# A recommender tower on one core: the rows of two chunks ride in the unused partitions of the other chunks' gathers

## The diff under test

Every gather's 11 partitions beyond the 117 now fetch rows of two chunks, those at places 14 and 21, that have no gathers of their own. The last chunk has eight columns of one run (39 rows) in place of four of two. 11 chunks' surplus rows make up the 117 rows of place 14, four more the 39 rows of place 21. ScalarE stores the 11 rows of each of these 15 chunks to DRAM (`extra`) ahead of its copies of that chunk, and at places 11 and 17 loads the collected rows into a buffer `xe`, from which spill, direct loads and transposes of the two chunks read. The gathers of a chunk wait also for the store from their slot. The indices' base is now loaded per column.

```diff
@@ -37,11 +37,20 @@
 DIRECT = {0: RS, 4: RS - 1}
 
 
-NS = [8] * 21 + [4]
-RUNS = [3] * 21 + [2]
+
+NS = [8] * 22
+RUNS = [3] * 21 + [1]
 CHUNKS = len(NS)
 N_MAX = max(NS)
-COL0 = [sum(NS[:c]) for c in range(CHUNKS + 1)]
+EXTRA = [14, 21]
+PLAIN = [c for c in range(CHUNKS) if c not in EXTRA]
+OVER = P - X3
+EXTRA_ROW0 = [sum(RUNS[c] * F for c in EXTRA[:k]) for k in range(len(EXTRA) + 1)]
+
+SOURCES = [-(-r // OVER) for r in EXTRA_ROW0]
+
+COLLECT = [11, 17]
+COL0 = [sum(NS[p] for p in PLAIN if p < c) for c in range(CHUNKS + 1)]
 B0 = [sum(n * r for n, r in zip(NS[:c], RUNS[:c])) for c in range(CHUNKS + 1)]
 COLS = [n * r * D for n, r in zip(NS, RUNS)]
 C_MAX = max(COLS)
...
@@ -69,7 +78,11 @@
 
 
 def batch_of(c, r, n):
-    return B0[c] + (r if r < RUNS[c] else 0) * NS[c] + n
+    return B0[c] + r * NS[c] + n
+
+
+def rows_of(c):
+    return RUNS[c] * F
 
 
 def field(a, i, o):
...
@@ -86,18 +99,22 @@
 LOADS = [sum(len(shifted(a, o)) for o in range(DIRECT[a])) if a in DIRECT else 1 for a in range(OPERANDS)]
 
 
-def fill_up(rows):
-    return np.concatenate([rows, rows[0:P - X3]])
-
-
-def gather_order(ids):
-
-    out = np.zeros((F, RS, COL0[-1]), ids.dtype)
-    for c in range(CHUNKS):
-        for r in range(RS):
+def gather_order():
+
+    fields, batches = np.zeros((2, P, COL0[-1]), np.int32)
+    for q, c in enumerate(PLAIN):
+        for row in range(P):
+            own, s = row, OVER * q + row - X3
+            source = c
+            if row >= X3:
+                own = row - X3
+                for k, extra in enumerate(EXTRA):
+                    if EXTRA_ROW0[k] <= s < EXTRA_ROW0[k + 1]:
+                        source, own = extra, s - EXTRA_ROW0[k]
             for n in range(NS[c]):
-                out[:, r, COL0[c] + n] = ids[batch_of(c, r, n)]
-    return fill_up(out.reshape(X3, COL0[-1]))
+                fields[row, COL0[c] + n] = own // RUNS[source]
+                batches[row, COL0[c] + n] = batch_of(source, own % RUNS[source], n)
+    return fields, batches
 
 
 def by_products(w1):
...
@@ -146,9 +163,10 @@
         ps_f = ctx.enter_context(nc.psum_tensor("ps_f", [P, 2, 512], F32))
 
         ids_sb = sb("ids_sb", [P, COL0[-1]], I32)
-        base_sb = sb("base_sb", [P, 1], I32)
+        base_sb = sb("base_sb", [P, COL0[-1]], I32)
         idx = sb("idx", [P, COL0[-1]], I32)
         xg = sb("xg", [P, XG_SLOTS, N_MAX * D])
+        xe = sb("xe", [X3, len(EXTRA), N_MAX * D])
         ops = sb("ops", [X3, 2, OPERANDS, C_MAX])
         z = sb("z", [X3, Z_SLOTS, C_MAX])
         h_sb = sb("h_sb", [P, 2, C_MAX // 2])
...
@@ -178,6 +196,7 @@
         ids_loaded = sem("ids_loaded")
         idx_made = sem("idx_made")
         gathered = [sem(f"gathered{c}") for c in range(CHUNKS)]
+        stored = [sem(f"stored{q}") for q in range(SOURCES[-1])]
         spilled = sem("spilled")
         loaded = [[sem(f"loaded{a}_{par}") for par in range(2)] for a in range(OPERANDS)]
         ident_loaded = sem("ident_loaded")
...
@@ -216,8 +235,19 @@
         LAST = CHUNKS - 1
         SPILL_CHUNK = 2 * X3 * N_MAX * D
 
+        GATHERS = [1 if c in EXTRA else NS[c] for c in range(CHUNKS)]
+
+        def fields_of(c):
+
+            if c in EXTRA:
+                return xe[0:rows_of(c), EXTRA.index(c), :]
+            return xg[0:rows_of(c), PLAIN.index(c) % XG_SLOTS, :]
+
+        def extra_rows(r0, r1):
+            return bass.AP(extra.tensor, r0 * N_MAX * D, [[N_MAX * D, r1 - r0], [1, N_MAX * D]])
+
         def x_row(c):
-            return RS * NS[c] * D
+            return COLS[c]
 
         def operand_rows(c, a):
 
...
@@ -225,15 +255,15 @@
                            [[x_row(c), F], [STEP[a] * x_row(c), RS], [1, COLS[c]]])
 
         def direct_rows(c, a, o, i0, i1):
-            return ops[RS * i0 + o:RS * (i1 - 1) + o + 1:RS, c % 2, a, 0:RS * NS[c] * D]
+            return ops[RS * i0 + o:RS * (i1 - 1) + o + 1:RS, c % 2, a, 0:COLS[c]]
 
         def spill_copy(c, copy):
             n = NS[c] * D
-            return bass.AP(spill.tensor, c * SPILL_CHUNK + copy * X3 * n, [[n, X3], [1, n]])
+            return bass.AP(spill.tensor, c * SPILL_CHUNK + copy * rows_of(c) * n, [[n, rows_of(c)], [1, n]])
 
         def x_parts(c):
 
-            return ps_x[:, 0:WINDOWS[c] * X3].rearrange("p (w f r) -> p r w f", w=WINDOWS[c], r=RS)[:, 0:RUNS[c]]
+            return ps_x[:, 0:WINDOWS[c] * rows_of(c)].rearrange("p (w f r) -> p r w f", w=WINDOWS[c], r=RUNS[c])
 
         def top1_half(m):
 
...
@@ -255,9 +285,9 @@
             sp.dma_start(ids_sb[:], ids).then_inc(ids_loaded, 16)
             sp.dma_start(base_sb[:], base).then_inc(ids_loaded, 16)
             for c in range(CHUNKS):
-                sp.wait_ge(gathered[c], 16 * NS[c])
+                sp.wait_ge(gathered[c], GATHERS[c] * 16)
                 for copy in range(2):
-                    sp.dma_start(spill_copy(c, copy), xg[0:X3, c % XG_SLOTS, 0:NS[c] * D]).then_inc(spilled, 16)
+                    sp.dma_start(spill_copy(c, copy), fields_of(c)).then_inc(spilled, 16)
                 if c >= 2:
                     sp.wait_ge(z_made, 2 * TILES * (c - 1))
                 if c == 0:
...
@@ -266,7 +296,7 @@
                     for o in range(DIRECT[a]):
                         for i0, i1, f in shifted(a, o):
                             sp.dma_start(direct_rows(c, a, o, i0, i1),
-                                         xg[RS * f:RS * (f + i1 - i0), c % XG_SLOTS, 0:NS[c] * D]
+                                         fields_of(c)[RUNS[c] * f:RUNS[c] * (f + i1 - i0)]
                                          ).then_inc(loaded[a][c % 2], 16)
                 sp.wait_ge(spilled, 32 * (c + 1))
                 for a in range(OPERANDS):
...
@@ -282,14 +312,16 @@
         @block.gpsimd
         def _(gp):
             gp.wait_ge(idx_made, 1)
-            for c in range(CHUNKS):
-                if c >= XG_SLOTS:
-                    gp.wait_ge(spilled, 32 * (c - XG_SLOTS + 1))
-                    gp.wait_ge(x_turned, c - XG_SLOTS + 1)
+            for q, c in enumerate(PLAIN):
+                if q >= XG_SLOTS:
+                    gp.wait_ge(spilled, 32 * (PLAIN[q - XG_SLOTS] + 1))
+                    gp.wait_ge(x_turned, PLAIN[q - XG_SLOTS] + 1)
+                    if q - XG_SLOTS < SOURCES[-1]:
+                        gp.wait_ge(stored[q - XG_SLOTS], 16)
                 for n in range(NS[c]):
                     at = COL0[c] + n
                     gp.indirect_dma_start(
-                        out=xg[:, c % XG_SLOTS, n * D:(n + 1) * D], out_offset=None, in_=table,
+                        out=xg[:, q % XG_SLOTS, n * D:(n + 1) * D], out_offset=None, in_=table,
                         in_offset=bass.IndirectOffsetOnAxis(ap=idx[:, at:at + 1].bitcast(U32), axis=0),
                     ).then_inc(gathered[c], 16)
 
...
@@ -313,12 +345,12 @@
                 mm.then_inc(h_turned, 1)
 
             def turn_x(c):
-                pe.wait_ge(gathered[c], 16 * NS[c])
+                pe.wait_ge(gathered[c], GATHERS[c] * 16)
                 if c > 0:
                     pe.wait_ge(x_copied, c)
                 for w in range(WINDOWS[c]):
-                    mm = pe.transpose(ps_x[:, w * X3:(w + 1) * X3], xg[0:X3, c % XG_SLOTS, w * P:(w + 1) * P],
-                                      id32[0:X3, 0:X3])
+                    n = rows_of(c)
+                    mm = pe.transpose(ps_x[:, w * n:(w + 1) * n], fields_of(c)[:, w * P:(w + 1) * P], id32[0:n, 0:n])
                 mm.then_inc(x_turned, 1)
 
             def gram(c, k):
...
@@ -505,6 +537,17 @@
             act.dma_start(bias2[:], b2_in).then_inc(top_loaded, 16)
             act.wait_ge(zeros_made, 1)
             for c in range(CHUNKS):
+                if c in COLLECT:
+                    k = COLLECT.index(c)
+                    for q in range(SOURCES[k + 1]):
+                        act.wait_ge(stored[q], 16)
+                    act.dma_start(fields_of(EXTRA[k]), extra_rows(EXTRA_ROW0[k], EXTRA_ROW0[k + 1])
+                                  ).then_inc(gathered[EXTRA[k]], 16)
+                if c in PLAIN and PLAIN.index(c) < SOURCES[-1]:
+                    q = PLAIN.index(c)
+                    act.wait_ge(gathered[c], GATHERS[c] * 16)
+                    act.dma_start(extra_rows(OVER * q, OVER * (q + 1)), xg[X3:P, q % XG_SLOTS, :]
+                                  ).then_inc(stored[q], 16)
                 copy_h(c)
                 if c > 0:
                     for k in range(BANKS[c - 1]):
...
@@ -548,7 +591,7 @@
                 op.then_inc(x_copied, 1)
 
             dv.wait_ge(ids_loaded, 32)
-            dv.tensor_tensor(idx[:], ids_sb[:], base_sb[:, 0:1].to_broadcast([P, COL0[-1]]),
+            dv.tensor_tensor(idx[:], ids_sb[:], base_sb[:],
                              ALU.add).then_inc(idx_made, 1)
             dv.memset(ops[:, :, OPERANDS - 1, :], 0.0).then_inc(thirds_cleared, 1)
             dv.memset(xdiag[:], 0.0)
...
@@ -614,8 +658,9 @@
```

(10 more changed lines are left out.)

## The computation

```python
e = jnp.stack([tbl_0[ids[:, 0]], ..., tbl_38[ids[:, 38]]], axis=1)      # [512, 39, 32]
def _cin_layer(h0, h, W):                                                # W: [F0 * Fi, 128]
    Wr = W.reshape(F0, Fi, K)
    return jnp.einsum('bid,bjd,ijk->bkd', h0, h, Wr)
conv1 = _cin_layer(x, x, W1)
hidden1, final1 = conv1[:, :64, :], conv1[:, 64:, :]
conv2 = _cin_layer(x, hidden1, W2)
z = jnp.sum(jnp.concatenate([final1, conv2], axis=1), axis=2)
h = jnp.concatenate([z, dense_ctx], axis=1)
h = jnp.maximum(h @ W_top1 + b_top1, 0.0)
h = jnp.maximum(h @ W_top2 + b_top2, 0.0)
y = h @ W_top3
```

## Baseline

| | |
|---|---|
| time, median of 3 runs (lowest, highest) | 284.58 us (282.08, 286.87) |
| the profiled execution's own time, its span | 284.48 us, 282.6 us |
| TensorE (PE) busy | 232.9 us (82%) |
| VectorE (DVE) busy | 168.5 us (60%) |
| ScalarE (ACT) busy | 155.7 us (55%) |
| GpSimd (POOL) busy, 172 gathers | 176.6 us (62%) |
| chain that ended last, share of the span | PE 27%, DMA 24%, POOL 19%, SyncE's queue 15% |

### Its profile

One profiled execution on the slowest core, in us unless ns is written; L12 is line 12 of the kernel. 1 busy time (PEld: TensorE's weight loads), 2 busy tenths in 40 slices (PEclk: granted clock), 3 DMA queues, 4 the chain that ended last, 5 costly groups with the idle time before them and its releaser, 6 DMA issues.

```text
span 282.6 us, 4325 instructions
## 1 busy us (share of the span) xinstructions
PE 232.9 (82%) x1475; PEld 148.6 (53%) x1475; DVE 168.5 (60%) x334; ACT 155.7 (55%) x343; POOL 176.6 (62%) x176
## 2 busy tenths in 40 slices
PE   0004969968979999997989999998979799999596
PEld 0001425334545685664645785772644657757485
DVE  2782656728746756738846738647736398754401
ACT  0000054690786765973984764964883819578301
POOL 2777777777777777777777777777777770000000
PEclk9999999995999999997999999999999999999799
DMA  7936576567665765668665665667664677410000
GB/s 217 372 94 193 148 226 176 150 175 236 195 204 159 222 202 161 192 158 252 189 208 163 201 201 160 199 164 240 196 186 142 195 215 241 141 52 0 2 0 3
DMA packets 36336, 48.27 MB, mean 171 GB/s; under 512 B 6563, under 2 KB 28174, under 8 KB 36186
## 3 DMA queue, kind: packets, MB, share of 16 engines
q1 hardware_dynamic: 29110, 41.14, 46.7%
q0 software_dynamic: 5504, 2.83, 6.6%
q10 hardware_dynamic: 1700, 4.03, 4.1%
HBM read 29.94 MB, written 5.15 MB: 124 GB/s over the span
## 4 chain that ended last, share of the span: by engine, by line
PE 27%; DMA 24%; POOL 19%; SPq 15%; issue 8%; DVE 4%; ACT 2%; POOLq 0%; DVEq 0%
POOL xg L291 19%; DMA ops<-spill 15%; PE ps_h L302 12%; SPq L268 11%; PE ps_f L340 5%; PE ps_g L334 4%; DMA xg<-table_in,idx 4%; DMA spill<-xg 4%; PE ps_f L347 3%; SPq L274 3%; DVE z L539 2%; DMA base_sb<-base_in 1%; SPq L260 1%; ACT gram_g L454 1%; ACT gram_g L455 1%
## 5 line engine op out<-in xcount | busy, mean ns | idle before, releaser
L291 POOL DMA_INDIRECT xg<-table_in,idx x172 | 176.4, 1025 | 56.9 <-issue 51.5
L539 DVE TENSOR_TENSOR z<-ops 117x384 f32<-117x384 f32 (+1 forms) x308 | 146.6, 541 | 85.1 <-DMA ops<-spill 57.2
L302 PE MATMUL ps_h<-z,w_pair 117*64 117x384 f32 (+1 forms) x616 | 132.8, 516 | 40.5 <-DVE z L539 40.4
L302 PEld LDWEIGHTS ps_h<-z,w_pair 117*64 117x64 f32 x616 | 54.8, 142 | 107.9 <-DVE z L539 60.0
L436 ACT COPY h_sb<-ps_h 128x384 f32<-128x384 f32 (+1 forms) x22 | 10.3, 469 | 59.4 <-PE ps_h L302 59.2
L334 PE MATMUL ps_g<-xdiag,hx 128*103 128x156 f32 x256 | 39.3, 303 | 3.6 <-DVE xdiag L547 2.2
L334 PEld LDWEIGHTS ps_g<-xdiag,hx 128*103 128x103 f32 x256 | 33.7, 169 | 16.2 <-issue 10.2
L454 ACT COPY gram_g<-ps_g 64x240 f32<-64x240 f32 (+1 forms) x43 | 24.9, 579 | 13.3 <-PE ps_g L334 12.8
L449 ACT COPY xdiag<-ps_x 32x234 f32<-32x234 f32 x84 | 29.2, 347 | 0.7
L455 ACT COPY gram_g<-ps_g 64x228 f32<-64x228 f32 (+1 forms) x43 | 23.9, 556 | 0.5
L457 ACT COPY gram_x<-ps_g 39x240 f32<-39x240 f32 x38 | 22.0, 578 | 0.4
(11 more groups left out here) (64 smaller groups left out, 89.7 us busy)
## 6 DMA issues: line engine op xcount, KB each, us to landing
ops<-spill SPq DMA_DIRECT2D x63, 351.0 KB
ops<-xg SPq DMA_DIRECT2D x84, 117.0 KB
spill<-xg SPq DMA_DIRECT2D x42, 117.0 KB
xg<-table_in,idx POOLq DMA_INDIRECT x172, 3.2
ops<-xg SPq DMA_DIRECT2D x21, 96.0 KB
w_c<-w_c_in ACTq DMA_DIRECT2D x1, 1280.0 KB, 7.3
w_t<-w_t_in ACTq DMA_DIRECT2D x2, 512.0 KB, 9.1
w_f<-w_f_in ACTq DMA_DIRECT2D x1, 640.0 KB, 8.8
```

What stands on the lines that cost most here:

```text
L291: gp.indirect_dma_start(out=xg[:, c % XG_SLOTS, n * D:(n + 1) * D], out_offset=None, in_=table, in_offset=bass.IndirectOffsetOnAxis(ap=idx ...
L302: mm = pe.matmul(ps_h[s * J:(s + 1) * J, c % 2, 0:half], w_pair[:, t, :], z[:, (TILES * c + t) % Z_SLOTS, s * half:(s + 1) * half], start= ...
L539: dv.tensor_tensor(z[:, k % Z_SLOTS, cols], ops[:, c % 2, a, cols], ops[:, c % 2, b, cols], ALU.mult).then_inc(z_made, 1)
```

## Measured

Faster: a run takes 2.6% less time than it did.

The kernel after takes 275.96 us, the median of 4 runs (273.7 to 276.55); the kernel before took 283.64 us beside it (4 runs, 282.08 to 286.87). The ratio is 0.9743, with a 95% interval of 0.9692 to 0.9794: some 7.5 us faster. The forecast was 280 us with a range down to 276.5 us: the direction was right, and the gain was about half again the 4.9 us of the forecast's sum.

What follows compares the result with a forecast made beforehand. GpSimd's gathers, SyncE's spills and loads, and TensorE were taken to run at nearly the same pace, TensorE nearly full. Gain 4.9 - 1 + 1.5 - 0.5 = 4.9 us; forecast 280 us, 8 times in 10 between 276.5 and 284.

Steps and rivals of the forecast that it cites:

- the 4.9 us of the forecast's sum: Whole predicted gain: 4.9 us idle returned, less 1 us kept, plus 1.5 us faster products, less 0.5 us for added transfers.
- the tail: End of the kernel: the last chunk keeps its 256 columns, so no gain was claimed there.
- TensorE's idle time in front of its product matmuls: Between 190 and 245 us, TensorE's products idled 4.9 us for DVE's z; earlier rows would give this back.
- 1 us for what would remain: Part of the 4.9 us idle, about 1 us, still held by SyncE's cadence of 8.75 us and DVE.
- that is what earlier rows give back: Claim that rows arriving sooner at places 15 to 20 return TensorE's 4.9 us of idle, less about 1 us.
- 1.5 us more for stretched products: TensorE's product blocks shrink from 5.42 to 4.67 us, 0.75 us a chunk, in perhaps two of six chunks.
- most of the 10.3 us by which the rows come sooner is off the path: Places 15 to 20: rows arrive 10.3 us sooner, but most of it gains nothing, TensorE being nearly full.
- ScalarE's stores, estimated at 0.5 us: Cost of 15 small stores and two collecting loads issued by ScalarE ahead of a copy that waits for TensorE: 0.5 us.
- the strongest way to the other side: ScalarE's issues delay each chunk's copies about 0.8 us, partly reaching TensorE, and SyncE keeps its pace: time near 286 us.

## Review

### Why the direction was right and the size too small

**The cause.** The kernel is faster because the rows of places 15 to 20 arrive eight gathers sooner, and for no other reason that the runs show. With eight gathers that nobody reads put back between places 13 and 15 and four at the end, all else as in the new kernel, the time was 284.32 us, ratio 0.9997 to the kernel before; with the same twelve put back behind the last gather it was 276.57 us, ratio 0.9728. The kernel after has 0.9743. So the number of gathers costs nothing that these runs resolve; it is the rows that wait behind them that count. In the profile, SyncE's spill store of place 18 starts at 201.32 us in place of 212.31 us, and its queue no longer stands still for rows: in front of the spills of places 15 to 18 it did so for 10.9 us together before, and for 0.2 us after.

**The four gathers of the last place.** The prediction put the gain at places 15 to 20 and gave the tail nothing. That was right: with the last place alone freed of its gathers the kernel took 284.51 us (ratio 1.0025), with place 14 alone 276.5 us (0.974).

**The idle time that comes back.** The prediction took TensorE's idle time in front of its product matmuls, 4.9 us, and took off 1 us for what would remain, a gain of 3.9 us. Over the same six places of work TensorE's idle time went from 4.9 to 1.5 us, a gain of 3.4 us. This term was about right; none of the 1.5 us left is a wait for `z`, all of it is for ScalarE's `hx`.

**The step that failed: "that is what earlier rows give back", with 1.5 us more for stretched products.** The prediction said that most of the 10.3 us by which the rows come sooner is off the path, since TensorE is nearly full, and gave the stretched products two places of six. The six places became 10.6 us shorter (67.3 to 56.7 us). It had read TensorE as full by its busy time, and the busy time held most of the wait. For the same 168 product matmuls of six places it fell from 35.7 to 28.4 us, 7.3 us in place of 1.5 us, with the granted clock at 1.00 in both. A place's 28 records ran off in 4.67 us where every `z` lay ready, and 20 of them took 5.08 us where VectorE made them one by one. The prediction saw one such pair (5.42 and 4.67 us), called it 0.75 us a place, and guessed two places; but a place whose products come in pieces loses more than a whole stretched block shows. The row that it took the 4.9 us idle from held the other part too: 140 products, 30.4 us busy, where five places at 4.67 us would be 23.4 us, so 7.0 us of waiting counted as busy. The rows of TensorE for one place show how it comes about: start us, us, of the products of place 18 in the kernel before.

```profile
223.17 1.51 PE L302 MATMUL ps_h<-z,w_pair 117*64 117x384 f32 x8
226.25 5.08 PE L302 MATMUL ps_h<-z,w_pair 117*64 117x384 f32 x20 [1.57 <-DVE z L539]
```

From 223.17 to 231.33 us are 8.2 us for work of 4.67 us; only 1.57 us of the difference is listed as idle. The weight loads' waits for `z` in the six places, 17.5 us before and 3.7 us after, show the same wait. So do the counts of matmul records of all shapes: 116 from 186 to 207 us and 99 from 207 to 228 us, against 163 from 228 to 249 us, while TensorE was busy for 19.62, 17.46 and 21.00 us of these. The page "Perfetto Trace Analysis" of the Trainium skill, section "Identifying the Most-Contended Engine", says that the matmul busy share is not a good measure of how near TensorE is to its limit, and names the weight loads' busy share as one of two to use instead. The trace agrees: while matmul busy was 62.35 us of 67.26 us (93%), weight loads were busy 39.12 us of it (58%); after, in the same work, 36.73 us of 56.66 us (65%).

**ScalarE's stores, estimated at 0.5 us, and the strongest way to the other side.** The prediction feared that these stores delay ScalarE's copies until the gain is eaten and the time ends near 286 us. Most of the issues take 0.29 us on ScalarE's queue. The kernel with all of them and with the gathers put back had ratio 0.9997 (0.9955 to 1.0038), so their cost isn't resolved, and the 286 us did not come. In the trace an issue falls beside a copy that runs: that at 158.84 us beside a copy from 158.82 us, the next copy follows at 159.07 us, and ScalarE then waits 4.84 us for the products of place 12.

**Where 10.6 us became 7.9 us.** The profiled spans differ by 282.6 - 274.7 = 7.9 us, while the six places were 10.6 us shorter (3.4 us of idle and 7.2 us of busy time). The new kernel was 1.7 us late at the products of place 12 already (165.80 against 164.07 us), ahead of any gather that the change removes. In the traces of the six kernels of the experiments this point lies between 164.6 and 167.6 us, and not by the number of stores: 164.6 us in the kernel with all 15 stores and the gathers put back, 166.4 us in the one with four stores alone. So the 1.7 us can't be put down to the stores; whether anything that all new kernels share costs a part of it is open. And 1.0 us goes behind place 18 (274.7 - 222.46 = 52.2 us against 282.6 - 231.33 = 51.3 us): the 40 matmul records of the last group's second layer took 7.09 in place of 6.11 us. The granted clock in just these stretches was 0.65 after and 0.76 before; ahead of both, in the 8.4 to 8.5 us in which the last place's Gram blocks are copied, TensorE was busy for 4.73 us. Of the kernel after (columns: us, busy us of TensorE, weight loads, VectorE, ScalarE, GpSimd; granted clock, DMA share, GB/s):

```profile
249.00:257.40 8.40, 4.73 (x37) 3.34 (x34) 4.69 (x11) 5.31 (x12) 0.00 (x0) 0.89 0.01 2
257.40:264.49 7.09, 7.09 (x42) 6.97 (x44) 0.00 (x0) 0.00 (x0) 0.00 (x0) 0.65 0.00 0
```

and of the kernel before:

```profile
257.40:265.94 8.54, 4.73 (x44) 3.51 (x40) 4.67 (x11) 5.76 (x14) 0.00 (x0) 0.97 0.01 2
265.94:272.05 6.11, 6.11 (x42) 5.99 (x44) 0.00 (x0) 0.00 (x0) 0.00 (x0) 0.76 0.00 0
```

This is one execution of each. In the traces of the six kernels of the experiments, every one of them with some or all of the change, the same 40 records took 6.2 to 6.4 us five times and 7.6 us once, so most of the 1.0 us goes with the execution and not with the change.

**What limits the loop now.** Not the gathers: with the eight of place 16 left out as well (that place then works on old rows), GpSimd's last gather started at 207.5 us in place of 217.9 us, and the time was 277.0 us, ratio 0.9736, no better than 0.9743 with them. In that kernel the spills from place 14 on stand 8.6 to 9.3 us apart, and TensorE shows no idle time from 199 to 248 us, though its weight loads still waited 6.1 us for `z` there. In the kernel after, part of the path runs over ScalarE's copies of the Gram blocks from 197 to 212 us, and weight loads waited 3.4 us for its `hx` (0.6 us before). Which of SyncE's cadence, VectorE's 14 halves of 0.55 us a place, ScalarE and TensorE binds first was not isolated. Whether the first four of the eight gathers pay more than the last four is open too: with four put back the ratio was 0.9772, with an interval (0.9634 to 0.9909) too wide to say.

### What to carry to other kernels

When an engine upstream paces a loop, price its relief from the distance between two equal milestones of the loop (here 67.3 us for six places) and from the same work where the input lay ready, not from the listed idle time of the engine at the end: matmuls that are fed piece by piece looked busy here. Before removing work from a queue, ask what stands behind it in that queue: eight of the twelve gathers were worth all 7.5 us, four were worth nothing that could be seen, and it was their place that decided. And once the pace has passed to others, more of the same relief need not pay: leaving out eight more gathers, those of place 16, gave nothing that could be seen.

### What the runs showed of the hardware that was not expected

- TensorE's modelled busy time can hold waits for data: 168 records of one shape at a granted clock of 1.00 added up to 35.7 us in one kernel and to 28.4 us in the other.
- GpSimd started an indirect gather of 128 rows every 1.33 us on average, nearly all of it without waiting for another engine: 171 steps from 5.27 to 232.79 us before, and 159 from 4.91 to 217.89 us (1.34 us) after. Twelve more of them, with nobody waiting for them, made no difference to the time (ratio 0.9728 with them and 0.9743 without).
- A gather of 16 KB took 3.2 us (before) and 3.4 us (after) from issue to landing, in the median. The page "DMA: Bandwidth & Descriptors" of the Trainium skill, section "Anatomy of one DMA — SWDGE (gpsimd) path", gives 2.0 us plus bytes over 436 GB/s, which would be about 2.04 us, an estimate by that page; the trace's gathers took longer, and the measurement decides.
